# Moving the third chunk's keys, the W_down load, the later chunks' attention and the last totals' banks in a fused mixer and feed-forward kernel

## What was changed

- "keys" of chunk 2 goes from ahead of slot 0 to behind it on TensorE, and 9 unread products (`warm_kz`) stand ahead of slot 0, in the bank KZ and behind the second chunk's exponentials. The unread products ahead of it are 5 and 2 (before: 2, 2 and 2); "keys" of chunk 1 goes behind `y_part`.
- The 1 MB of W_down is loaded ahead of the first part of W and the first chunk of xt.
- Two of the variance and mean copies go from VectorE to ScalarE (`ve1`), and `outs` goes to the front of VectorE's table.
- The folded W_down parts 2 and 3 are made in OD (before: KZ and VB), one slot apart, and the slots of the stages that prepare chunks 1 to 3 move: the transform of chunk 1 from slot 4 to 3, of chunk 2 from 11 to 9, of chunk 3 from 19 to 16, with the attention stages that feed them.
- The totals of the last chunk go to the banks FX and VB (before: KZ and OD, of which OD held chunk 2's total).
- At the end, three products of the second half of the last total are issued ahead of the last slot's share of the first half.

```diff
--- before.py
+++ after.py
@@ -32,6 +32,7 @@
 
 NBANKS = 4
 LAG = 6
+TAIL = 3
 
 WHOLE = (0, 1)
 
@@ -41,70 +42,69 @@
 
 
 PE_STAGES = {
-    -1: [("warm", 9), ("keys", 0), ("warm", 2), ("w", 0), ("center", 0), ("warm", 2), ("w_rest", 0), ("x_part", 0), ("w", 1), ("w", 2), ("keys", 1),
-        ("w_rest", 1), ("w", 3), ("warm", 2), ("y_part", 0), ("w_rest", 2), ("ones", 0), ("w_rest", 3), ("keys", 2)],
-    1: [("keys", 3)],
-    2: [("m", 0), ("m", 1)],
-    3: [("m", 2)],
-    4: [("fwht", 1), ("m", 3)],
-    5: [("ones", 1)],
-    11: [("fwht", 2)],
+    -1: [("warm", 9), ("keys", 0), ("warm", 5), ("center", 0), ("w", 0), ("warm", 2), ("x_part", 0), ("w_rest", 0), ("w", 1), ("w", 2),
+        ("w_rest", 1), ("w", 3), ("y_part", 0), ("keys", 1), ("w_rest", 2), ("ones", 0), ("w_rest", 3), ("warm_kz", 9)],
+    0: [("keys", 2)],
+    1: [("m", 0)],
+    2: [("m", 1)],
+    3: [("fwht", 1), ("m", 2)],
+    4: [("keys", 3), ("m", 3), ("ones", 1)],
+    9: [("fwht", 2)],
     12: [("ones", 2)],
-    19: [("fwht", 3)],
-    21: [("ones", 3)],
+    16: [("fwht", 3)],
+    18: [("ones", 3)],
 }
 ACT_STAGES = {
-    -1: [("setup", 0), ("own", 0), ("decay", 0), ("keys", 0), ("ratio", 0), ("signs", 0), ("w_hi", 0), ("center", 0), ("recip", 0), ("w_lo", 0), ("w_hi", 1),
-        ("w_hi", 2), ("w_lo", 1), ("w_hi", 4), ("keys", 1), ("w_hi", 3), ("w_hi", 5), ("square", 0), ("rstd2", 0), ("norm1", 2), ("f_hi", 0),
-        ("w_lo", 2), ("keys", 2), ("w_lo", 3), ("recip", 1), ("keys", 3)],
-    0: [("m_hi", 0)],
-    1: [("m_hi", 1), ("w_hi", 6)],
-    2: [("m_hi", 2), ("w_hi", 7)],
-    4: [("square", 1), ("m_hi", 3)],
-    5: [("exp_block", (("recip", 2), ("rstd2", 1))), ("f_hi", 1)],
-    9: [("x_hi", 2)],
-    11: [("square", 2)],
-    12: [("exp_block", (("recip", 3), ("rstd2", 2))), ("f_hi", 2)],
-    17: [("x_hi", 3)],
-    19: [("square", 3)],
-    20: [("exp_block", (("rstd2", 3),))],
-    21: [("f_hi", 3)],
+    -1: [("setup", 0), ("own", 0), ("decay", 0), ("keys", 0), ("ratio", 0), ("signs", 0), ("center", 0), ("recip", 0), ("w_hi", 0), ("w_lo", 0), ("w_hi", 1),
+        ("w_hi", 2), ("w_lo", 1), ("w_hi", 3), ("w_hi", 4), ("ve1", 2), ("square", 0), ("ve1", 3), ("keys", 1), ("rstd2", 0), ("norm1", 2), ("f_hi", 0),
+        ("w_lo", 2), ("recip", 1), ("w_lo", 3), ("w_hi", 5), ("keys", 2)],
+    1: [("m_hi", 0), ("w_hi", 6)],
+    2: [("m_hi", 1), ("w_hi", 7)],
+    3: [("square", 1), ("m_hi", 2)],
+    4: [("exp_block", (("recip", 2), ("m_hi", 3), ("rstd2", 1), ("keys", 3))), ("f_hi", 1)],
+    6: [("x_hi", 2)],
+    9: [("square", 2)],
+    12: [("exp_block", (("rstd2", 2), ("recip", 3))), ("f_hi", 2)],
+    14: [("x_hi", 3)],
+    16: [("square", 3)],
+    18: [("exp_block", (("rstd2", 3),)), ("f_hi", 3)],
 }
 DVE_STAGES = {
-    -1: [("stats1", 0), ("setup_rows", 0), ("norm1", 0), ("setup_shift", 0), ("stats1", 1), ("scan_a", 0), ("mix_den", 0),
+    -1: [("stats1", 0), ("setup_rows", 0), ("norm1", 0), ("setup_shift", 0), ("stats1", 1), ("outs", 0), ("scan_a", 0), ("mix_den", 0),
         ("av", 0), ("scan_av", 0), ("mix_num", 0), ("estimate", 0), ("newton", 0), ("stats1", 2), ("stats1", 3),
         ("scan_a", 1), ("root", 0), ("f_scaled", 0), ("mix_den", 1), ("f_lo", 0), ("av", 1), ("scan_av", 1), ("mix_num", 1),
-        ("outs", 0), ("estimate", 1), ("newton", 1), ("x1", 1)],
-    0: [("m_lo", 0)],
-    1: [("m_lo", 1), ("scan_a", 2)],
-    2: [("mix_den", 2), ("m_lo", 2)],
-    3: [("scan_av", 2)],
-    4: [("m_lo", 3), ("mix_num", 2)],
-    5: [("root", 1), ("f_scaled", 1), ("f_lo", 1), ("scan_a", 3), ("estimate", 2)],
-    7: [("newton", 2), ("x1", 2)],
-    8: [("mix_den", 3), ("scan_av", 3), ("mix_num", 3), ("x_lo", 2)],
-    12: [("root", 2), ("f_scaled", 2), ("f_lo", 2)],
-    15: [("estimate", 3)],
-    16: [("newton", 3), ("x1", 3), ("x_lo", 3)],
-    20: [("root", 3), ("f_scaled", 3)],
-    21: [("f_lo", 3)],
+        ("estimate", 1), ("newton", 1), ("x1", 1)],
+    0: [("scan_a", 2), ("mix_den", 2)],
+    1: [("m_lo", 0)],
+    2: [("m_lo", 1)],
+    3: [("scan_av", 2), ("m_lo", 2), ("mix_num", 2)],
+    4: [("m_lo", 3), ("root", 1), ("f_scaled", 1), ("f_lo", 1), ("estimate", 2), ("newton", 2)],
+    5: [("x1", 2)],
+    6: [("scan_a", 3), ("x_lo", 2)],
+    8: [("mix_den", 3), ("scan_av", 3)],
+    9: [("mix_num", 3)],
+    12: [("root", 2), ("f_scaled", 2), ("f_lo", 2), ("estimate", 3)],
+    13: [("newton", 3), ("x1", 3)],
+    14: [("x_lo", 3)],
+    18: [("root", 3), ("f_scaled", 3), ("f_lo", 3)],
 }
 POOL_STAGES = {
-    -1: [("rstd1", 0), ("rstd1", 1), ("norm1", 1), ("fly", 0), ("error", 0), ("fly", 1), ("fly", 2), ("rstd1", 2), ("fly", 3), ("rstd1", 3),
-        ("fly", 4), ("norm1", 3), ("fly", 6), ("fly", 5), ("fly", 7), ("error", 1), ("w_lo", 4), ("w_lo", 5)],
-    1: [("av", 2), ("w_lo", 6)],
-    2: [("w_lo", 7), ("av", 3)],
-    4: [("x1_first", 0)],
-    6: [("error", 2)],
+    -1: [("rstd1", 0), ("rstd1", 1), ("fly", 0), ("fly", 1), ("error", 0), ("norm1", 1), ("fly", 2), ("rstd1", 2), ("fly", 3), ("rstd1", 3),
+        ("fly", 4), ("fly", 6), ("fly", 5), ("fly", 7), ("w_lo", 4), ("error", 1), ("w_lo", 5), ("av", 2), ("norm1", 3)],
+    1: [("w_lo", 6)],
+    2: [("w_lo", 7)],
+    3: [("error", 2)],
+    5: [("av", 3)],
+    6: [("x1_first", 0)],
     9: [("sum", 2)],
     11: [("error", 3)],
-    18: [("sum", 3)],
+    16: [("sum", 3)],
 }
 
 
 def stages(table):
 
-    return [item for q in range(-1, SLOTS) for item in table.get(q, [])]
+    return [part for q in range(-1, SLOTS) for item in table.get(q, []) for part in (item[1] if item[0] == "exp_block" else (item,))]
 
 
 def places(table, name):
@@ -245,13 +245,13 @@
         def total(g, t):
 
             if g == LAST:
-                return (OD, KZ)[(g + t) % 2][:, 0:GT * len(GROUPS[g])]
+                return (FX, VB)[t][:, 0:GT * len(GROUPS[g])]
             return (OD, KZ)[g % 2][:, t * GT:(t + 1) * GT]
 
         def fill(item):
 
             if item[0] == "m":
-                return (KZ, VB)[M_FULL.index(item[1]) % 2]
+                return (KZ, VB, OD, OD)[M_FULL.index(item[1])]
             return UG[INDEX[item] % NBANKS]
 
         def ring(tile, q):
@@ -277,11 +277,13 @@
             if item[0] == "m":
                 k = M_FULL.index(item[1])
                 if k == 0:
-                    eng.wait_ge(a_ready, NG)
+                    eng.wait_ge(a_ready, 3)
                 elif k == 1:
                     eng.wait_ge(e_ready, 3)
+                elif k == 2:
+                    eng.wait_ge(x1_ready, 1)
                 else:
-                    wait_shared(eng, "m_lo", M_FULL[k - 2])
+                    wait_shared(eng, "m_lo", M_FULL[2])
                 return
             n = INDEX[item] - NBANKS
             if n >= 0:
@@ -407,9 +409,9 @@
             sp.dma_start(HI[:, :], consts).then_inc(const_in, 16)
             load_x(1)
             load_ctx(0)
+            sp.dma_start(DN[:, :, :], w_down).then_inc(down_in, 16)
             load_w(0, 0)
             load_xt(0)
-            sp.dma_start(DN[:, :, :], w_down).then_inc(down_in, 16)
             load_w(1, 0)
             load_x(2)
             load_w(0, 1)
@@ -513,15 +515,22 @@
                     act.wait_ge(centers, 1)
                     act.activation(AT[:, :, :, :].rearrange("p o t q -> p t o q"), FX[:, :].rearrange("p (t o q) -> p t o q", t=CT, o=CT),
                                    ACT.Copy).then_inc(at_ready, 1)
+                elif name == "ve1":
+
+                    act.wait_ge(mv1, g + 1)
+                    part = slice(GB * g, GB * (g + 1))
+                    act.activation(VE1[:, part], MV1[:, part, 1], ACT.Copy, bias=EPS).then_inc(ve1, 1)
+                    if g in ON_ACT["norm1"]:
+                        act.activation(NM1[:, part], MV1[:, part, 0], ACT.Copy, scale=-1.0).then_inc(nm1, 1)
                 elif name == "norm1":
 
                     act.wait_ge(rstd1, g + 1)
-                    act.wait_ge(nm1, g - 1)
+                    act.wait_ge(nm1, ON_ACT["norm1"].index(g) + 1)
                     for n in range(GB * g, GB * (g + 1)):
                         act.activation(NMR[:, n:n + 1], NM1[:, n:n + 1], ACT.Copy, scale=RS1[:, n:n + 1]).then_inc(shifted, 1)
                     for b in range(GB):
                         n = GB * g + b
-                        act.wait_ge(shifted, GB * (g - 2) + b + 1)
+                        act.wait_ge(shifted, GB * ON_ACT["norm1"].index(g) + b + 1)
                         i = act.activation(X[:, n, :], X[:, n, :], ACT.Identity, scale=RS1[:, n:n + 1], bias=NMR[:, n:n + 1])
                     i.then_inc(by_act["norm1"], 1)
                 elif name == "keys":
@@ -680,10 +689,9 @@
                     for n in range(GB * g, GB * (g + 1)):
                         i = dve.bn_aggr(MV1[:, n, :], BS1[:, n, :])
                     i.then_inc(mv1, 1)
-                    dve.wait_ge(mv1, g + 1)
```

(37 more changed lines are left out.)

## The computation

```python
# attention-like mixer: a scan over the 128 tokens, k = layernorm(x), v = ctx
no = maximum(o, u + kt); A = exp(o - no); E = exp(u + kt - no)
y = (A * p + E * vt) / (A * q + E)                  # p, q: decayed sums of exp(k) * v and exp(k)
x = x + tanh(g_xattn) * wkv(w, u, layernorm(x), ctx)
# gated feed-forward between two Hadamard transforms
h = fwht(layernorm(x) * SU_ug) / 64
h = silu((h @ W_gate.T) * s_gate) * ((h @ W_up.T) * s_up)
h = fwht(h * SU_dp) / 64
x = x + tanh(g_ffn) * ((h @ W_down.T) * s_dp)
```

## Where the time went without the edit

| | |
|---|---|
| time, median of 2 runs | 121.08 us (119.01 and 123.15) |
| time of the profiled execution | 119.89 us |
| its span | 117.7 us |
| TensorE busy | 103.4 us, 88% |
| VectorE busy | 71.9 us, 61% |
| ScalarE busy | 66.7 us, 57% |
| GpSimd busy | 62.9 us, 53% |
| TensorE on the chain that ended last | 61% of the span |
| HBM read and written | 6.51 MB and 1.05 MB |

### Its profile

One profiled execution on the slowest core, in us unless ns is written; L12 is line 12 of the kernel. 1 busy time (PEld: TensorE's weight loads), 2 busy tenths in 40 slices (PEclk: granted clock), 3 DMA queues, 4 the chain that ended last, 5 costly groups with the idle time before them and its releaser, 6 DMA issues.

```text
span 117.7 us, 2009 instructions
## 1 busy us (share of the span) xinstructions
PE 103.4 (88%) x722; PEld 93.7 (80%) x722; DVE 71.9 (61%) x147; ACT 66.7 (57%) x144; POOL 62.9 (53%) x75
## 2 busy tenths in 40 slices
PE   6996998269999999599928999999999999994990
PEld 5875796159676679499818999999999999993980
DVE  0598999799999964693995138973108911314111
ACT  4298586793885649744135897554569724322400
POOL 7018898999928999056264542723421542332310
PEclk9999999999999999999997699999999999999999
DMA  2989998000000000000000000200000010000111
GB/s 66 285 275 402 418 409 352 4 11 0 0 0 0 3 0 6 0 0 0 0 0 0 6 0 0 89 0 6 0 0 0 26 71 0 0 0 35 54 45 45
DMA packets 2891, 7.67 MB, mean 65 GB/s; under 512 B 321, under 2 KB 706, under 8 KB 2754
## 3 DMA queue, kind: packets, MB, share of 16 engines
q1 hardware_dynamic: 2882, 7.56, 17.3%
HBM read 6.51 MB, written 1.05 MB: 64 GB/s over the span
## 4 chain that ended last, share of the span: by engine, by line
PE 61%; DVE 12%; DMA 8%; ACT 6%; issue 5%; SPq 3%; POOL 2%; POOLq 1%; DVEq 0%; ACTq 0%
PE UG L939 31%; PE OD L977 9%; DMA WN<-in_weights 8%; PE KZ L977 5%; PE KZ L869 3%; PE VB L869 3%; PE FX L856 1%; PE FX L893 1%; PE FX L902 1%; DVE DEN L710 1%; DVE FL L767 1%; PE UG L878 1%; POOL HL L477 1%; DVE XT L782 1%; ACT L549 1%
## 5 line engine op out<-in xcount | busy, mean ns | idle before, releaser
L477 POOL TENSOR_TENSOR HL<-H,HH 128x256 fp32r<-128x256 f32 x32 | 27.1, 852 | 39.3 <-ACT HH L608 39.3
L796 DVE SCALAR_TENSOR_TENSOR H<-S,ALPHA,UG 128x256 f32<-128x256 f32 x32 | 15.0, 476 | 19.3 <-ACT S L617 19.3
L617 ACT ACTIVATE S<-UG,HI 128x256 f32<-128x256 f32 x32 | 15.0, 469 | 18.3 <-PE UG L939 18.3
L939 PE MATMUL UG<-FH,WTH 128*128 128x256 f32 x128 | 22.3, 296 | 1.5 <-ACT FH L602 1.5
L939 PE MATMUL UG<-FL,WTH 128*128 128x256 f32 x128 | 20.8, 286 | 0.9 <-DVE FL L767 0.9
L939 PEld LDWEIGHTS UG<-FH,WTH 128*128 128x128 f32 x128 | 17.9, 189 | 3.5 <-issue 3.3
L939 PE MATMUL UG<-FH,WTL 128*128 128x256 f32 x128 | 20.5, 284 | 0.0
L608 ACT ACTIVATE HH<-H 128x256 fp32r<-128x256 f32 x32 | 13.1, 410 | 10.4 <-DVE H L796 10.1
L939 PEld LDWEIGHTS UG<-FL,WTH 128*128 128x128 f32 x128 | 17.8, 194 | 1.0 <-DVE FL L767 1.0
L939 PEld LDWEIGHTS UG<-FH,WTL 128*128 128x128 f32 x128 | 17.5, 192 | 0.0
L977 PE MATMUL OD<-HH,MH 128*128 128x256 f32 x40 | 11.6, 289 | 1.6 <-DVE XT L782 1.6
(11 more groups left out here) (130 smaller groups left out, 201.8 us busy)
## 6 DMA issues: line engine op xcount, KB each, us to landing
WN<-in_weights SPq DMA_DIRECT2D x4, 512.0 KB, 10.3
DN<-in_w_down SPq DMA_DIRECT2D x1, 1024.0 KB, 8.9
out<-XT SPq DMA_DIRECT2D x3, 256.0 KB, 2.5
X<-in_x SPq DMA_DIRECT2D x2, 256.0 KB, 3.7
V<-in_ct SPq DMA_DIRECT2D x2, 256.0 KB, 8.1
XT<-in_xt SPq DMA_DIRECT2D x2, 256.0 KB, 9.2
X<-in_x SPq DMA_DIRECT2D x1, 512.0 KB, 10.3
V<-in_ct SPq DMA_DIRECT2D x1, 512.0 KB, 12.4
```

The lines of the kernel that those rows point to most:

```text
L477: pool.tensor_tensor(HL[:, q % JT, 0:n], ring(H, q), HH[:, q % JT, 0:n].bitcast(F32), ALU.subtract).then_inc(h_lo, 1)
L617: act.activation(ring(S, q), gate_part(q), ACT.Silu, scale=VT[:, V_SGATE + j:V_SGATE + j + 1]).then_inc(silu_ready, 1)
L796: dve.scalar_tensor_tensor(out=ring(H, q), in0=ring(S, q), scalar=ALPHA[:, j:j + 1], in1=up_part(q), op0=ALU.mult, op1=ALU.mult).then_inc( ...
L939: return pe.matmul(dst.rearrange("p (g n) -> p g n", n=GT), w[:, m, j, t, :], f[:, chunks, t, :], start=start, stop=stop, skip_group_check ...
```

## On the chip

New time over old: 0.9468, so faster.

| | before | after |
|---|---|---|
| median time | 119.98 us (118.86 to 123.15, 10 runs) | 112.81 us (112.24 to 113.86, 11 runs) |
| ratio | | 0.9468, 95% interval 0.9416 to 0.9521 |
| span of the profiled execution | 117.7 us | 112.0 us |
| TensorE busy | 103.4 us, 88% | 104.3 us, 93% |
| mean granted clock of TensorE in that execution | 0.986 | 1.000 |

Here and in the experiments the ratio leaves out the executions that took over 1.5% longer than the fastest one of the same kernel, so it stands for 6.3 us of about 119.1, while the medians of all runs are 7.2 us apart. The profiled execution of the changed kernel took 113.84 us, among the longest of it.

What follows compares the result with a forecast made beforehand. TensorE sets the time from the first slot, so gaps are summed: feed 3.7, clock 1.5, bank wait 1.57, last products 0.4, front 0, together 7.1 us; 117.7 - 7.1 + 2.2 gives 112.8 us, range 110.5 to 116.

Steps and rivals of the forecast that it cites:

- the feed of chunks 1 and 2: Middle of the kernel: both chunks' inputs come earlier, so 3.7 of 4.2 us of TensorE waits go.
- Chunk 1: TensorE's 1.45 us wait for its scaled input goes; variance before the table-swap block makes it ready about 2 us early.
- Chunk 2: Waits of 0.80 and 1.95 us for x's high and low parts; low part only just in time two slots sooner.
- The clock: TensorE's clock fell after the wait in the middle; without that wait about 1.5 us come back.
- The front: Ahead of slot 0: y part up to 1 us sooner, but nine unread products cost about 3.9 us; counted 0.
- The end: Last chunk's totals in free banks FX and VB: the 1.57 us wait for chunk 2's total is gone.
- The reordered last products: At the end: they hide some of the wait for the last low part, estimated at 0.4 us.

## Afterwards

### Why the prediction was right, and where its sum was off

**The main cause.** TensorE sets the time of this kernel from the first slot on, and the change closed gaps in its work: it is busy for 103.4 us before and 104.3 after, while the span fell from 117.7 to 112.0 us. The largest part is the feed of chunks 1 and 2, with the fall of the clock that follows from its waits: in the two traces the stretches of chunks 1 to 3 gained 3.07 of the 5.7 us, the end 1.95 and the front 0.69. With only the stages of chunks 1 to 3 put back to their old slots the kernel took 118.42 us, 5.6 us more than the changed kernel's 112.81, and no gain was left (ratio to the kernel before 0.998). The waits came back with them: 1.93 us for chunk 1, 1.96 and 2.33 us for chunk 2, none, none and 1.17 us in the changed kernel. They came back 2.0 us longer than in the kernel before (6.22 us in sum against 4.20), so the 5.6 us overstate the feed.

**Chunk 1: right.** The prediction said that taking its variance before the block that swaps ScalarE's table, instead of inside a later one, has the input ready about 2 us early. Slot 8 now starts with no wait, and the time from slot 7's start to its own is 1.61 us shorter. The input was early by less than said: its high part was done at 46.68 us and its low part at 47.41, 1.0 and 1.2 us before the products that read them.

**Chunk 2: over-counted.** It said that the low part of x would be just in time for a transform two slots sooner. It was 1.17 us late, and the sum for the variance 0.35 us. The timelines of ScalarE, VectorE and GpSimd in the changed kernel (start us, us, what); the first row makes the high part, the second is chunk 3's first running sum, the last makes the low part:

```profile
50.24 0.63 ACT L584 ACTIVATE XH<-XT 128x512 fp32r<-128x512 f32 x1 [0.24 <-DVE XT L753]
50.53 1.38 DVE L664 TENSOR_TENSOR_SCAN SQ<-D,EA 128x512 f32<-128x512 f32 x1
50.78 2.19 POOL L353 TENSOR_TENSOR V<-EA,V 128x512 f32<-128x512 f32 x1
51.95 1.57 DVE L371 TENSOR_TENSOR XL<-XT,XH 128x512 fp32r<-128x512 f32 x1
```

The low part's subtraction took 1.57 us, where the same step took 0.68 us in the trace before; GpSimd's product, which takes 1.27 us elsewhere, took 2.19 beside it. That is 0.9 us. The prediction was content that the step no longer stands behind three stages of chunk 3 on VectorE; it still stands behind one, the running sum of 1.38 us, and started 1.08 us after the high part was done (50.87 us). Either would account for most of the wait. The Trainium skill, SBUF — State Buffer, "Who interferes with whom", states that a VectorE instruction with two inputs in SBUF contends with a GpSimd instruction that reads SBUF; here both have two such inputs, and the rows agree. In all five traces in which the two steps overlap they took 1.57 to 1.59 and 2.19 to 2.21 us; with the stages of chunks 1 to 3 put back, where they lie 5 us apart, 0.69 and at most 1.32. Neither was moved alone.

**Chunk 3: left out.** The prediction priced no cost for moving its transform from slot 19 to 16. Before, it had no wait; now it waits 1.11 and 0.32 us. With it two slots later both waits were gone and the median was 112.22 us, 0.6 us less (1.4 us by the spans of the profiled executions). By the traces this is the term that is missing in the sum; the medians alone do not show it clear of the noise. Where the prediction counted 3.7 us of waiting less from the feed, the two traces show 4.20 - 1.52 - 1.43 = 1.25 us less, 1.52 us being what is left of chunk 2's waits.

**The clock: right, but larger than said.** The prediction took back 1.5 us for a fall of the clock behind chunk 2's wait. With that wait filled by unread products in the kernel before, the granted clock of the profiled execution stayed at 1.00 from 64 to 68 us, where it had been 0.66. The falls to the lower of the two levels, 1.2 of 2.4 GHz, stand behind idle time of TensorE in every trace that has one: behind 0.80 and 1.95 us in the kernel before, 1.96 and 2.33 with the old stages of chunks 1 to 3, 2.23 with chunk 2's wait filled, 3.32 without the unread products. But a wait of 2.23 us ahead of slot 0 also passed without a fall, in the kernel before. What was missed is that the fall strikes a varying number of times: the mean granted clock of 21 executions of the kernel before, timed beside the experiments, was 0.957 to 0.985, below full in every one, that of 13 executions of the changed kernel 0.996 to 1.000. The 7 of the 21 with 0.957 or 0.958 took 121.3 us in the median, the 12 with 0.982 to 0.985 took 118.9: 2.4 us for what would be two more falls, an estimate of 1.2 us each. The Trainium skill, TensorE: Matmul & The Clock Gate, "What's actually happening", says "the default state is throttled, and activity releases the throttle"; these runs agree in so far as every fall that they show stands behind idle time.

**The front: right in the sum, wrong in its meaning.** The prediction saw the nine unread products as 3.9 us that merely fill what the front gains, and counted 0. They take 3.88 us, slot 0 starts 0.08 us sooner, and the whole front put back cost only 0.65 us. But they hold the clock: with them alone taken out TensorE was idle for 3.32 us, the first products ran at half clock (0.50 from 24 to 28 us), and the kernel took 115.22 us (113.61 to 115.95), 2.4 us more. The wait of 0.85 us for slot 0's low part also vanished, uncounted.

**The end: right.** It said that the last totals in free banks remove a wait of 1.57 us in full. With the old banks the kernel took 114.59 us, 1.8 us more, with a wait of 1.59 us. The reordered last products were put at 0.4 us; between the two traces that stretch became 0.1 us shorter.

**Why 112.8 was still met.** The sum said 7.1 us of span; the two profiled executions differ by 5.7, and the ratio stands for 6.3. The terms missed on chunks 2 and 3 were offset in part by slot 0's low part, and the prediction started from one execution of the kernel before, while that of the changed kernel happened to be 1.0 us above its median. To meet the median within 0.1 us was luck; the direction, the range and the main causes were not.

**Open.** The feed, the banks and the front, undone one by one, cost 5.6, 1.8 and 0.65 us, 8.0 in sum, more than the 6.3 to 7.2 us of the whole change. They are not independent: an open gap can also let the clock fall, and a late slot can be absorbed by the next wait. How much of the sum is which was not separated. Of the front, the early load of W_down and the stages moved off VectorE were not tried apart.

### What to carry to other kernels

When one engine sets the time, list its gaps and ask of each which queue position made the input late; moving a stage forward pays only until its own inputs are late, and too far opens a new gap (chunk 3 here, three slots sooner). Price a gap of two or three microseconds of TensorE with the fall of the clock behind it (1.2 to 1.5 us here), and expect it in some executions and not in others; unread products that just span an unavoidable gap can be worth their place (ahead of slot 0 here), while ones that outlast it give back what they win (behind chunk 2's high part). Keep the last total of a pipeline in a bank that nobody has to empty first.

### What the runs showed of the hardware that was not expected

- The fall of the clock is not a property of the program alone: the same kernel showed mean granted clocks of 0.957, 0.971 and 0.985 in different executions, steps of 0.014. That would be 1.7 us of 118 if all of it fell on work; between the executions it was about 1.2 us a step.
- At full granted clock a slot of 18 products took 2.04 us in one stretch of the changed kernel (45.65 to 47.69 us) and 2.11 us in another (54.16 to 56.27 us). Either pace can hold for long: from slot 17 to slot 30, with no wait in between and the same code, TensorE took 27.99 us in the trace of the changed kernel (72.58 to 100.57) and 27.04 us in that with the last totals in their old banks (72.50 to 99.54).
- The changed kernel's 13 executions fall into two groups, 7 of 112.24 to 112.81 us and 6 of 113.53 to 113.86, with nothing between. The 0.95 us between the two paces would be enough for that; that it is the cause is not shown, since only one execution, of the longer group, has a trace.
- The running sum on VectorE, GpSimd's product and VectorE's subtraction end at 51.91, 52.97 and 53.52 us, one behind the other, although GpSimd's product started at 50.78 us, beside the running sum: both later steps took 0.9 us more than elsewhere.
